# Four of eight columns of every second permutation batch made on ScalarE instead of VectorE

## The edit

ScalarE makes the moving operands of columns 0 to 3 of every first permutation batch of a pair (s = 0), in `moving_part`: |iota - hi| for each column, one Relu(1 - x) over the four, then a copy scaled with each of the two payloads, 13 operations in all. VectorE makes columns 4 to 7 of it and all eight of the second batch. TensorE waits for both engines.

```diff
+            SHARE = B // 2
+            AWAYH, HOTH = ph.sb("AWAYH", [P, SHARE, LB], F16), ph.sb("HOTH", [P, SHARE, LB], F16)
+            moving_act, away_high, hot_high = ph.sem("moving_act"), ph.sem("away_high"), ph.sem("hot_high")
...
+                    def moving_part(k):
+                        b = k * 2
+                        if not (isinstance(k, int) and k == 0):
+                            act.wait_ge(moving_act, k)
+                            act.wait_ge(placed, b - 1)
+                        for u in range(SHARE):
+                            ins = nc.scalar.activation(AWAYH[:, u, :], iotaF[:, 0:LB], ACT.Abs,
+                                                       bias=hi32[:, bass.ds(b * B + u, 1)], scale=-1.0)
+                        ins.then_inc(away_high, 1)
+                        act.wait_ge(away_high, k + 1)
+                        nc.scalar.activation(HOTH[:, :, :], AWAYH[:, :, :], ACT.Relu, bias=1.0,
+                                             scale=-1.0).then_inc(hot_high, 1)
+                        act.wait_ge(hot_high, k + 1)
+                        for u in range(SHARE):
+                            one = bass.ds(b * B + u, 1)
+                            for f in range(2):
+                                ins = nc.scalar.activation(
+                                    MV[:, 0, u, f, :], HOTH[:, u, :], ACT.Copy,
+                                    scale=pay[:, one, f:f + 1].rearrange("p o f -> p (o f)"))
+                        ins.then_inc(moving_act, 1)
...
                                 narrow(t * 2 + s, s, t)
+                                moving_part((j * 4 + q) * 2 + s)
                                 low_hot((j * 4 + q) * 2 + s)
...
-                        for u in range(B):
+                        for u in range(SHARE if s == 0 else 0, B):
                             one = bass.ds(b * B + u, 1)
...
                             hold(pe, "tensor", low, half + 1)
+                            pe.wait_ge(moving_act, half + 1)
```

## What the kernel has to compute

```python
gathered = xs[src]
sums = jax.ops.segment_sum(gathered, dst, num_segments=N_NODES)
counts = jax.ops.segment_sum(jnp.ones((src.shape[0],), dtype=xs.dtype), dst, num_segments=N_NODES)
return sums / jnp.maximum(counts, 1.0)[:, None]
```

## Where the time went without the edit

| What | Value |
|---|---|
| median of 3 runs | 10316.11 us (10308.15 to 10323.68) |
| the profiled execution, own time | 10316.07 us |
| its span | 10314.3 us |
| the lines that make `MV` (L830), first to last start | 1010.3 to 2170.9 us, 3328 operations |
| all gathers of this layer (`mean_G`, L291) | 1616, 1716.5 us busy, mean 1062 ns |
| all gathers of another layer (`edge_a_G`, L291) | 1616, 1528.8 us busy, mean 946 ns |
| granted TensorE clock, 1700 to 1900 us | 0.50 |

### Its profile

The page is one execution under the profiler, slowest core; times in us unless marked ns, Lnnn a source line. Parts: engine busy times, 40 slices in busy tenths (PEclk is TensorE's granted clock), DMA queues, the critical chain, the costliest instruction groups (busy, mean ns, idle before and its releaser), DMA issues. The chain is left out here.

```text
span 10314.3 us, 202652 instructions
## 1 busy us (share of the span) xinstructions
PE 6574.7 (64%) x56556; PEld 5598.2 (54%) x56557; DVE 6217.8 (60%) x12082; ACT 2358.2 (23%) x5007; POOL 6466.0 (63%) x6528
## 2 busy tenths in 40 slices
PE   3433555542788888888466666666687777777565
PEld 2333444441566666666455555555556666666464
DVE  4466888845566666664311111116878888888786
ACT  0122444420233333332000000004740000000153
POOL 4777777773577777774477777772027777777400
PEclk5555555555677777776555555555568888888755
DMA  2111111111122222221122222225743333333374
GB/s 54 47 46 46 48 47 48 48 51 28 47 51 51 51 51 51 51 52 29 53 79 76 78 78 79 76 79 177 241 130 103 103 104 104 104 103 103 107 243 151
DMA packets 567619, 842.93 MB, mean 82 GB/s; under 512 B 166602, under 2 KB 229100, under 8 KB 567560
## 3 DMA queue, kind: packets, MB, share of 16 engines
q1 hardware_dynamic: 332632, 514.90, 15.3%
q0 software_dynamic: 234928, 327.28, 13.5%
HBM read 652.22 MB, written 189.42 MB: 82 GB/s over the span
## 5 line engine op out<-in xcount | busy, mean ns | idle before, releaser
L291 POOL DMA_INDIRECT gate_a_G<-gate_table,idx_now x1616 | 1531.7, 948 | 1118.0 <-DVE idx_now L312 599.5
L291 POOL DMA_INDIRECT mean_G<-x_pad,idx_now x1616 | 1716.5, 1062 | 548.4 <-issue 482.2
L291 POOL DMA_INDIRECT attention_G<-att_table,idx_now x1616 | 1625.4, 1006 | 591.8 <-issue 508.7
L291 POOL DMA_INDIRECT edge_a_G<-edge_table,idx_now x1616 | 1528.8, 946 | 723.7 <-issue 479.0
L2157 PEld LDWEIGHTS PS<-parts,gate_a_OHT 128*128 128x128 bf16 x19392 | 1351.6, 112 | 109.0 <-issue 109.0
L1478 PE MATMUL PS<-attention_MSG,attention_OH 128*128 128x260 f32 x3232 | 1203.2, 550 | 298.7 <-DVE parts L1402 298.7
L2157 PE MATMUL PS<-parts,gate_a_OHT 128*128 x19392 | 1386.2, 245 | 0.0
L344 PE MATMUL PS<-mean_G,mean_OH 128*128 128x65 f32 x3232 | 741.7, 421 | 815.9 <-DMA mean_G<-x_pad,idx_now 786.4
L312 DVE COPY idx_now<-src_idx 128x8 uint32 (+1 forms) x408 | 75.5, 186 | 1952.3 <-DMA edge_a_G<-edge_table,idx_now 1282.2
L1478 PEld LDWEIGHTS PS<-attention_MSG,attention_OH 128*128 128x128 f32 x3232 | 891.5, 284 | 545.1 <-DVE parts L1402 329.0
L344 PEld LDWEIGHTS PS<-mean_G,mean_OH 128*128 128x128 f32 x3232 | 704.6, 330 | 863.6 <-issue 863.6
(11 more groups left out here) (458 smaller groups left out, 9850.9 us busy)
## 6 DMA issues: line engine op xcount, KB each, us to landing
held<-gate_a_HS SPq DMA_DIRECT2D x202, 260.0 KB, 2.3
gate_b_HS<-held SPq DMA_DIRECT2D x202, 260.0 KB, 3.1
attention_KEYS<-key_flat SPq DMA_DIRECT2D x203, 256.0 KB
one_hots<-mean_OHB SPq DMA_DIRECT2D x202, 256.0 KB
edge_a_KEYS<-key_flat SPq DMA_DIRECT2D x202, 256.0 KB, 3.8
held<-edge_a_HS SPq DMA_DIRECT2D x202, 256.0 KB, 2.1
edge_b_HS<-held SPq DMA_DIRECT2D x202, 256.0 KB, 3.0
edge_b_OH<-one_hots SPq DMA_DIRECT2D x202, 256.0 KB, 2.9
```

The source lines that it names most:

```text
L291: pool.indirect_dma_start(out=ring(s, u), out_offset=None, in_=table, in_offset=bass.IndirectOffsetOnAxis(ap=idx_now[:, s, u:u + 1], axis= ...
```

## A guess before measuring

The prediction took GpSimd's gathers to set the permutation stage's pace; better alignment of the first comparison would save up to 60 us, half counted as 0.3 x 104 = 31 us, giving 10285 us, between 10235 and 10325.

## Timing with the edit

The edit saved 0.65% of the run time.

The changed kernel takes 10249.94 us (median of 4 runs, 10225.46 to 10264.53) against 10313.38 us before (4 runs, 10308.15 to 10323.68): ratio 0.9935, 95% interval 0.9914 to 0.9956, 63 us faster. The profiled execution took 10264.53 us with a span of 10262.7 us and is the slowest of the four; its span is 51.6 us shorter than the one before.

What follows compares the result with a forecast made beforehand.

Steps and rivals of the forecast that it cites:

- the gathers set the pace, and VectorE doesn't: Permutation stage: GpSimd's gathers fill the stretch at 1.39 us each where 0.94 + 0.30 would do; VectorE idles 62.4 us in 500.
- ScalarE's new work doesn't hold up PE: Permutation stage: ScalarE gains an estimated 3.5 to 4 us a batch, within its 5.0 us idle, so PE isn't held up.
- the first comparison starts about 0.45 us into a gather and delays the next by 0.3 instead of 0.88 us: Permutation stage: comparison comes 1.8 us earlier in each batch, saving 0.58 us a batch, up to 60 us.
- only half of it counts, 31 us of 60: Permutation stage: the gather ring's loop is nearly as tight as the gathers, so 0.3 x 104 = 31 us is counted.
- the second comparison could meet the gathers in their worst alignment: Permutation stage, first comparison keeping its own: 0.56 us more a batch, 58 us, 10374 us; slower by over 0.2% got 0.13.

## Looking back

### Why the prediction was right in direction and range, and short in size

The forecast was 10285 us, 31 us faster; it came out 63 us faster. The main cause is the one it named: GpSimd issues gathers back to back and sets the pace of the stage, a one-hot comparison of VectorE that is running when a gather starts holds that gather up, and moving 8 of 32 small operations shifted the first comparison of each batch to a better place in the gathers' cycle of 1.25 us. A batch has two such comparisons: the first makes the one-hots of the gathered rows (`mean_OH`), the second the low one-hots of the permutation (`mean_OHL`). The delay of a comparison is what the gathers under it take over 0.94 us; that of the first fell from 0.85 to 0.35 us a batch.

**That the gathers set the pace, and VectorE doesn't: right.** With the change VectorE's waiting for rows in 500 us doubled, 62.4 to 124.3 us. Two spare operations a batch added to VectorE in the old kernel made it 99 us faster (10220.5 us against 10319.2); five columns moved instead of four, which leaves VectorE the least work, made it 33 us slower than the old kernel (10352.2 us). That shows alignment rather than work as the cause.

**That ScalarE's new work doesn't hold up PE: right for the time, not to the letter.** It takes 3.5 us a batch, against an estimate of 3.5 to 4. In 500 us TensorE (PE) now waits 14.5 us for ScalarE's moving operands and 34.5 us for its low one-hots, for neither before; but it also waits 98.6 us for rows to land before its sums (51.5 before), and gather buffers still come free 4.7 us or more before they are needed, so none of this reaches the gathers.

**That the first comparison starts about 0.45 us into a gather and delays the next by 0.3 instead of 0.88 us: right.** It starts at 0.46 us (median), and the mean delay fell from 0.85 to 0.35 us; the typical delayed gather took 1.24 us, 0.30 over. Four further kernels, which leave VectorE 30, 26 or 22 of the 32 operations or give it 34, were forecast to start it at 0.60, 0.92, 0.00 and 0.25 us; measured was 0.59, 0.90, 0.01 and 0.23.

**That only half of it counts, 31 us of 60, since the loop of the two-deep gather ring (issue, landing, PE's sums, the buffer free) is nearly as tight as the gathers: wrong, this is the step that failed.** All of it counted, because that loop has several microseconds to spare. In the old kernel's timeline, 1803 to 1816 us:

```profile
1804.24 3.67 PE L344 MATMUL PS<-mean_G,mean_OH 128*128 128x65 f32 x16 [0.42 <-DMA mean_G<-x_pad,idx_now]
...
1815.04 0.94 POOL L291 DMA_INDIRECT mean_G<-x_pad,idx_now  x1 [0.30 <-issue]
```

PE ends the 16 matmuls of a batch at 1807.91 us, and the first gather into the buffer that this frees starts at 1815.04 us, 7.1 us later. Over the stage, with eight gathers to a batch, that margin is 4.8 to 7.6 us (median 6.2) in the old kernel and 4.7 to 7.8 us (median 5.5) in the changed one. The 7.0 us in 500 that the changed kernel's groups put down to GpSimd waiting for TensorE are ordinary gaps between gathers, at most 0.31 us each. In the old kernel, the changed one and the four further ones a batch took 10.04 to 10.14 us plus the delays, down to 10.32 us in the best one, whose margin is still 2.8 us at the least.

**That the second comparison could meet the gathers in their worst alignment, priced as a risk of 58 us and put at nothing in the forecast: it went the good way, by luck.** It is released by the landing of rows, and its delay fell from 0.30 to 0.17 us a batch. Both together are 0.63 us, times 104 batches 65 us; in the trace the stage from its first to its last `MV` operation became 60.9 us shorter. The rest is about what a few long gaps between gathers took more (over 0.45 us; beyond the usual 0.3 they add up to 12.9 us, 6.7 before), whose reason stays open. How the second comparison lands in the cycle was not worked out for any kernel, and it is most of why one column moved gave 19 us instead of the 44 us forecast (its delay there was 0.50 us), and three columns 33 instead of 8 (0.16 us).

That the delay belongs to the comparison's operands is read from the old kernel's trace alone; no run changed the operands by themselves. After the permutation the same comparison runs with its counting row in PSUM, the memory that TensorE adds up in, instead of SBUF, where its other operand lies; timeline, 2240 to 2264 us:

```profile
2244.24 0.94 POOL L291 DMA_INDIRECT mean_G<-x_pad,idx_now  x1 [0.30 <-issue]
...
2244.89 1.23 DVE L794 TENSOR_TENSOR mean_OH<-PS,key 128x1024 f32<-128x1024 f32 x1 [0.41 <-issue]
2245.49 0.94 POOL L291 DMA_INDIRECT mean_G<-x_pad,idx_now  x1 [0.30 <-issue]
```

It starts 0.65 us into a gather, where the comparison from SBUF cost the next gather about 0.5 us; here the next one takes 0.94 us. None of the 144 gathers from 2180 to 2360 us took 1 us or more. The comparisons there start 0.18 to 0.72 us after a gather's start (one 1.82 us, in a long gap), so none shows what happens right at a gather's start. In the permutation stage TensorE adds up in the PSUM columns that hold the row, and a kernel with the row elsewhere in PSUM was not run.

The Trainium skill, in SBUF — State Buffer, Who interferes with whom and SBUF: two separate sides, says that a VectorE instruction with two inputs in SBUF contends with a GpSimd instruction that reads SBUF (a gather reads its row numbers there, `idx_now`), and one with a single SBUF input, outside the two-port modes, doesn't. The trace agrees: 1.83 us under the comparison with both operands in SBUF, 0.94 us with one in PSUM, and 0.94 us under the small operations. It also says that whichever starts first has the shared pair of ports for its whole instruction. For a comparison that starts first that fits (the gather ends 0.81 to 0.82 us after it). For a gather that starts first it doesn't: a comparison 0.46 us into a gather ran its usual 1.21 us, and the measurement decides.

### What to carry to other kernels

Where a saturated engine is held up by a periodic operation of another one, time depends on where in the cycle that operation starts, and it can go up when work is taken away and down when work is added. Before crediting a shift of work to the engine that was relieved, look at the durations of the instructions on the engine that sets the pace, and try a few spare operations on the other: a time that doesn't follow the amount of work shows alignment. What is won so is fragile: two small operations more or less moved the time by 19 to 99 us here. Taking an operand of the comparison out of SBUF may take away the dependence itself: with its row in PSUM, in the stage behind, it delayed none of 144 gathers, but this stage was not run so.

### What the runs showed of the hardware

A gather of 128 rows costs GpSimd 0.94 us and a gap of 0.30 us, and is sensitive to a comparison of VectorE only near its start. The first comparison of a batch (both operands in SBUF), where it starts 0.01 us after the gather, holds it for its whole length (2.04 us, with five columns moved); at 0.10 us it still does (2.13 us, with one column moved), and at 0.23 us it doesn't (0.94 us, with two spare operations). The second comparison, which starts after a wait of VectorE, left the gather alone already at 0.12 us (0.94 us, with three columns moved) and, the one time it started there, at 0.01 us (0.94 us, in the changed kernel); the cause of that difference stays open. A held gather ends 0.81 to 0.82 us after the end of the comparison, whether that came early or late: with five columns moved the comparison ended at 1600.07 us (1598.85 + 1.22) and the gather at 1600.88 (1598.84 + 2.04), in the changed kernel at 1808.49 and 1809.31. So the delay by the first comparison grows with its median starting point, over five kernels: 0.13, 0.35, 0.49, 0.71, 0.85 us a batch at 0.23, 0.46, 0.59, 0.90, 1.04 us. It reaches 1.07 us where the comparison starts 0.01 us into the next gather, and falls away behind that.
